# Two mixture layers around attention: 71 row tiles with spare rows by parity, and attention's first batch prepared in another order

### Which function is being tuned?

```python
def moe(x):                                    # x: 4096 rows of 256
    rn = (xf - mu) * rsqrt(var + EPS) * ln_gamma + ln_beta
    probs = softmax(rn @ gate_w.T)             # 8 experts
    rw, sel = top_k(probs, 2)
    h = gelu(einsum('nc,efc->enf', xf, w1))    # F = 512
    y = einsum('enf,ecf->enc', h, w2)
    return einsum('enc,ne->nc', y, comb)       # comb: rw at the 2 chosen experts

x = x + 0.5 * moe(layernorm(x))
x = x + attention(layernorm(x))   # B 8, T 512, 16 heads, D_K 16, D_V 64, causal softmax, Wq, Wk, Wv, Wo
x = x + 0.5 * moe(layernorm(x))
```

### What does the change do?

Tiles become 71. The spare rows become two sets of 128, taken by the parity of the tile, and an add no longer waits for its neighbour's landing where the next tile is past the last one used. After the first mixture SyncE, ScalarE, VectorE and TensorE wait only for the last tile's product, and start on attention's weights; x of the first batch is loaded from ScalarE's queue once all adds have landed; GpSimd still waits for the adds. The first batch's turns, q and k each have a PSUM bank of their own, and the second halves of q and k a staging buffer of their own (in ctx). In all batches q and k of heads 0 to 7 come first, their rows are stored and loaded back, and then those of heads 8 to 15. Staging buffers belong to q and to k, not to the halves.

```diff
-NS = N * TOPK // P + E
+NS = N * TOPK // P + E - 1
...
-ROWS = N + P
+ROWS = N + 2 * P
...
 class Moe, sync:
-        sp.dma_start(self.xf_d[SPARE:ROWS, :], c.zero_row[:]).then_inc(self.comb_stored, 16)
+        sp.dma_start(self.xf_d[SPARE:ROWS, :].rearrange("(b p) c -> p b c", p=P),
+                     c.zero_row[:].unsqueeze(1).to_broadcast([P, 2, XW])).then_inc(self.comb_stored, 16)
...
 class Moe, pool:
+        pool.iota(m.spare[:], pattern=[[0, (NS + 1) // 2], [P, 2]], base=N - MIDDLE, channel_multiplier=1,
+                  allow_small_or_imprecise_dtypes=True).then_inc(self.landed_counted, 1)
...
+    def wait_tiles(self, eng):
+        eng.wait_ge(self.y_done, NS)
+
     def wait_added(self, eng):
         for p in range(2):
-            eng.wait_ge(self.added[p], 16 * (NS // 2))
+            eng.wait_ge(self.added[p], 16 * ((NS + 1 - p) // 2))
...
 class Moe, route (wsel is the tile's expert, E where the tile is past the last one that is used):
-        do(dve.scalar_tensor_tensor(out=m.same[:, 0:NS - 1], in0=m.wsel[:, 0:NS - 1], scalar=float(E - 1),
-                                    in1=m.wsel[:, 1:NS], op0=ALU.min, op1=ALU.is_equal))
+        do(dve.tensor_tensor(m.same[:, 0:NS - 1], m.wsel[:, 0:NS - 1], m.wsel[:, 1:NS], ALU.is_equal))
+        do(dve.scalar_tensor_tensor(out=m.same[:, 0:NS - 1], in0=m.wsel[:, 1:NS], scalar=float(E),
+                                    in1=m.same[:, 0:NS - 1], op0=ALU.is_equal, op1=ALU.max))
...
-        do(dve.tensor_scalar(m.wsel[:], bank[3][:, 0:NS], 0.0, c.spare_row[:, 0:1], ALU.is_equal, ALU.mult))
+        do(dve.scalar_tensor_tensor(out=m.wsel[:], in0=bank[3][:, 0:NS], scalar=0.0, in1=m.spare[:, 0:NS],
+                                    op0=ALU.is_equal, op1=ALU.mult))
...
 steps_of_batch:
-        places[4][0], places[4][2] = ("qk", 1, 0, 1), ("qk", 1, 1, 0)
+        places[4][0], places[4][2] = ("qk", 1, 1, 0), ("qk", 1, 0, 1)
...
 def before_batches():
-    return [("load", 1), ("weights", 0), ("moments", 1), ("norm", 1), *[("turn_x", 1, k) for k in range(KC)],
-            *[("qk", 1, w, t) for w in range(2) for t in range(2)], *[("v", 1, i, 0) for i in range(TB - 1)]]
+    return [("weights", 0, 4), ("moments", 1), ("weights", 4, 6), ("norm", 1), ("weights", 6, W_CHUNKS),
+            *[("turn_x", 1, k) for k in range(KC)], *[("qk", 1, w, t) for t in range(2) for w in range(2)],
+            *[("v", 1, i, 0) for i in range(TB - 1)]]
...
+    def staging(self, b, w, t):
+
+        if isinstance(b, int) and b < 0 and t:
+            return [ct[:, w, :] for ct in self.ct]
+        return [x[:, 0:T] for x in self.staged[w]]
...
+    ALONE = KC + 4
+
+    def home(self, b, n):
+
+        return self.c.bank[n if isinstance(b, int) and b < 0 and n < self.ALONE else 7]
+
     def wait_bank_free(self, eng, b, n):
 
         number = self.before(self.used, b) + n
+        if isinstance(b, int) and b < 0 and n < self.ALONE:
+            number = KC if n >= KC else 0
...
     def act_weights(self, act):
         for n in range(W_CHUNKS):
+            if n == 2:
+                self.mixture.wait_added(act)
+                self.load_x(act, -1)
...
 class Attention, sync:
-        def load_rows(b):
-            for t in range(2):
-                sp.wait_ge(self.staged_out[t], 96 * (b + 2))
-            for g in range(NG):
+        def load_rows(b, t):
+            for w in range(2):
+                sp.wait_ge(self.staged_out[w][t], 48 * (b + 2))
+                sp.sem_inc(self.c.waited, 1)
+            for g in range(t * NG // 2, (t + 1) * NG // 2):
...
-                    store_rows(w, t)
-                    if w == 1 and t == 1:
-                        load_rows(b)
+                    store_rows(b, w, t)
+                    if w == 1:
+                        load_rows(b, t)
...
 class Attention, scalar:
-                    if w or not isinstance(b, int) or b >= 0:
-                        act.wait_ge(self.staged_out[t], 96 * (b + 1) + 48 * w)
-
-                    act.activation(m.staged[t][0][:, 0:T], bank, ACT.Copy, scale=SCALE[w]).then_inc(self.high_ready, 1)
+                    if not isinstance(b, int) or b >= 0:
+                        act.wait_ge(self.staged_out[w][1 - t], 48 * (b + 1 + t))
+                        act.wait_ge(self.staged_out[w][t], 48 * (b + 1))
+                    act.activation(m.staging(b, w, t)[0], bank, ACT.Copy, scale=SCALE[w]).then_inc(self.high_ready, 1)
...
 class Attention, tensor:
-        pe.wait_ge(self.w_lo, W_CHUNKS)
...
+                if isinstance(b, int) and b < 0 and n in (KC, self.ALONE):
+                    pe.wait_ge(self.w_lo, {KC: 2, self.ALONE: W_CHUNKS}[n])
...
 build, between the first mixture and attention:
         def _(sp):
-            after_first(sp)
+            first.wait_tiles(sp)
...
         def _(pool):
-            after_first(pool)
+            first.wait_added(pool)
...
         def _(act):
-            after_first(act)
+            first.wait_tiles(act)
...
         def _(dve):
-            after_first(dve)
+            first.wait_tiles(dve)
...
         def _(pe):
-            after_first(pe)
+            first.wait_tiles(pe)
```

More of the change, by code:

```diff
@@ L43 @@
 ROUND = 6
-assert (NS - 6) % ROUND == 0 and ROUND % XG == 0
+assert (NS - 5) % ROUND == 0 and ROUND % XG == 0
 STAGED = 3
@@ L108, in __init__ @@
         self.token = sb("token", [P, NT], F32)
-        self.spare_row = sb("spare_row", [P, 1], F32)
         self.zero_row = sb("zero_row", [P, XW], F32)
@@ L123, in __init__ @@
         self.waited = sem("waited")
-    CONSTS = 13
+    CONSTS = 12
     def sync(self, sp):
@@ L148, in pool @@
         c.did(pool.iota(self.token[:], pattern=[[P, NT]], base=-MIDDLE, channel_multiplier=1,
-                        allow_small_or_imprecise_dtypes=True))
-        c.did(pool.iota(self.spare_row[:], pattern=[[1, 1]], base=N - MIDDLE, channel_multiplier=1,
                         allow_small_or_imprecise_dtypes=True))
@@ L189, in __init__ @@
         self.ids = sb("ids", [P, NS], I32)
-        self.landed = sb("landed", [P, NS], I32)
+        self.landed = sb("landed", [P, NS + 1], I32)
         self.expert_of = sb("expert_of", [P, NS, E], F32)
@@ L227, in __init__ @@
             self.same = sb("same", [P, NS], F32)
+            self.spare = sb("spare", [P, NS + 1], F32)
             self.wsel = sb("wsel", [P, NS], F32)
@@ L309, in sync @@
         sp.wait_ge(c.const, c.CONSTS)
-        sp.dma_start(self.xf_d[SPARE:ROWS, :], c.zero_row[:]).then_inc(self.comb_stored, 16)
+        sp.dma_start(self.xf_d[SPARE:ROWS, :].rearrange("(b p) c -> p b c", p=P),
+                     c.zero_row[:].unsqueeze(1).to_broadcast([P, 2, XW])).then_inc(self.comb_stored, 16)
         for sum_d in self.sums:
-            sp.dma_start(sum_d[SPARE:ROWS, :], c.zero_row[:, 0:C]).then_inc(self.sum_started, 16)
+            sp.dma_start(sum_d[SPARE:ROWS, :].rearrange("(b p) c -> p b c", p=P),
+                         c.zero_row[:, 0:C].unsqueeze(1).to_broadcast([P, 2, C])).then_inc(self.sum_started, 16)
         rows = self.xf_d[0:N, :].rearrange("(t p) c -> p t c", p=P)
@@ L388, in low_parts @@
                     .then_inc(self.lo_done, 1)
-        pool.iota(m.landed[:], pattern=[[16, NS // 2], [0, 2]], base=16, channel_multiplier=0)\
+        pool.iota(m.landed[:], pattern=[[16, (NS + 1) // 2], [0, 2]], base=16, channel_multiplier=0)\
             .then_inc(self.landed_counted, 1)
+        pool.iota(m.spare[:], pattern=[[0, (NS + 1) // 2], [P, 2]], base=N - MIDDLE, channel_multiplier=1,
+                  allow_small_or_imprecise_dtypes=True).then_inc(self.landed_counted, 1)
         done = 0
@@ L423, in add @@
             elif len(self.sums) == 1:
-                landed = pool.value_load(m.landed[0:1, j - 1:j], min_val=16, max_val=16 * (NS // 2))
+                landed = pool.value_load(m.landed[0:1, j - 1:j], min_val=16, max_val=16 * ((NS + 1) // 2))
                 pool.wait_ge(self.added[1 - j % 2], landed)
@@ L549, in route @@
         do(dve.tensor_reduce(m.wsel[:], m.past[:], AX.X, ALU.add))
-        do(dve.scalar_tensor_tensor(out=m.same[:, 0:NS - 1], in0=m.wsel[:, 0:NS - 1], scalar=float(E - 1),
-                                    in1=m.wsel[:, 1:NS], op0=ALU.min, op1=ALU.is_equal))
-        dve.wait_ge(self.landed_counted, 1)
+        do(dve.tensor_tensor(m.same[:, 0:NS - 1], m.wsel[:, 0:NS - 1], m.wsel[:, 1:NS], ALU.is_equal))
+        do(dve.scalar_tensor_tensor(out=m.same[:, 0:NS - 1], in0=m.wsel[:, 1:NS], scalar=float(E),
+                                    in1=m.same[:, 0:NS - 1], op0=ALU.is_equal, op1=ALU.max))
+        dve.wait_ge(self.landed_counted, 2)
         do(dve.scalar_tensor_tensor(out=m.landed[:, 0:NS - 1], in0=m.same[:, 0:NS - 1], scalar=-16.0,
@@ L637, in rounds @@
             body(0, j, (j >= 0, j >= 1, True, j >= 2))
-        with eng.Fori(0, (NS - 6) // ROUND) as n:
+        with eng.Fori(0, (NS - 5) // ROUND) as n:
             for r in range(4, 4 + ROUND):
```

(55 more changed lines are left out.)

### What did one profiled run look like?

The page is one execution under the profiler, slowest core; times in us unless marked ns, Lnnn a source line. Parts: engine busy times, 40 slices in busy tenths (PEclk is TensorE's granted clock), DMA queues, the critical chain, the costliest instruction groups (busy, mean ns, idle before and its releaser), DMA issues.

```text
span 1521.2 us, 30315 instructions
## 1 busy us (share of the span) xinstructions
PE 1267.5 (83%) x8722; PEld 1044.3 (69%) x8723; DVE 919.8 (60%) x2313; ACT 727.7 (48%) x1870; POOL 756.7 (50%) x617
## 2 busy tenths in 40 slices
PE   2729999998158999989999999999865549999996
PEld 2718888887036677767677767777545438888885
DVE  6474444444317787777777787877737654444442
ACT  3433333333126666676666666666613343333332
POOL 7615677765104434434434344344418416777774
PEclk9999999999569999999999999999985559999998
DMA  8543444443361705234261607051016434444443
GB/s 283 167 129 58 71 76 75 74 73 58 90 154 37 165 7 136 44 101 78 73 106 41 138 9 154 17 134 33 1 37 193 128 118 66 75 77 74 74 74 46
DMA packets 95236, 134.71 MB, mean 89 GB/s; under 512 B 17360, under 2 KB 60880, under 8 KB 95184
## 3 DMA queue, kind: packets, MB, share of 16 engines
q1 hardware_dynamic: 62928, 78.94, 21.6%
q0 software_dynamic: 27648, 38.36, 15.6%
q10 hardware_dynamic: 4608, 16.78, 3.5%
HBM read 72.43 MB, written 61.61 MB: 88 GB/s over the span
## 4 chain that ended last, share of the span: by engine, by line
PE 63%; DVE 16%; ACT 7%; DMA 6%; issue 5%; POOL 2%; POOLq 0%; SPq 0%; ACTq 0%; DVEq 0%; PEldq 0%
PE psum L73 14%; PE psum L75 12%; PE psum L74 12%; PE psum L1289 6%; ACT p_rows L1096 5%; DVE negmax L1185 5%; PE psum L670 4%; PE psum L1301 4%; PE psum L1230 3%; PE psum L597 3%; PE psum L664 2%; PE psum L590 2%; PE psum L1238 2%; DVE p_rows L1120 1%; DMA x_after_first<-y,ids 1%
## 5 line engine op out<-in xcount | busy, mean ns | idle before, releaser
L1120 POOL TENSOR_SCALAR p_rows<-p_rows,factor 128x128 f32<-128x128 f32 (+3 forms) x256 | 274.0, 1088 | 421.3 <-DVE factor L1194 421.3
L1096 ACT ACTIVATE p_rows<-psum,negmax 128x512 f32<-128x512 f32 (+3 forms) x512 | 263.7, 534 | 132.3 <-DVE negmax L1185 132.3
L1185 DVE TENSOR_REDUCE negmax<-psum 128x1 f32<-128x512 f32 (+3 forms) x512 | 209.4, 482 | 52.6 <-PE psum L1238 52.6
L694 ACT ACTIVATE h<-psum 128x512 f32<-128x512 f32 x144 | 86.1, 598 | 322.6 <-PE psum L75 322.6
L720 DVE TENSOR_TENSOR xt_lo<-psum,xt_hi 128x256 fp32r<-128x256 f32 x144 | 61.2, 425 | 257.8 <-ACT xt_hi L698 254.6
L413 POOL DMA_INDIRECT xg<-moe_xf,ids x144 | 142.6, 990 | 125.2 <-issue 75.7
L1289 PE MATMUL psum<-ident,p_rows 128*128 128x128 f32 x1280 | 164.9, 277 | 26.0 <-ACT p_rows L1096 22.9
L1289 PEld LDWEIGHTS psum<-ident,p_rows 128*128 128x128 f32 x1280 | 146.1, 142 | 43.1 <-ACT p_rows L1096 22.6
L73 PE MATMUL psum<-w_hi,ht_lo 128*128 x576 | 173.3, 301 | 0.2
L74 PE MATMUL psum<-w_lo,ht_hi 128*128 x576 | 161.0, 279 | 0.0
L75 PE MATMUL psum<-w_hi,ht_hi 128*128 x576 | 160.4, 278 | 0.0
(11 more groups left out here) (165 smaller groups left out, 2818.6 us busy)
## 6 DMA issues: line engine op xcount, KB each, us to landing
staged<-in_w ACTq DMA_DIRECT2D x32, 512.0 KB, 3.7
q_rows<-q_rows_d SPq DMA_DIRECT2D x64, 192.0 KB, 8.1
k_rows<-k_rows_d SPq DMA_DIRECT2D x64, 192.0 KB, 8.6
moe_xf<-xf SPq DMA_DIRECT2D x16, 512.0 KB, 4.2
q_rows_d<-xn_or_qk SPq DMA_DIRECT2D x24, 256.0 KB
k_rows_d<-xn_or_qk SPq DMA_DIRECT2D x24, 256.0 KB
x_rows<-in_x SPq DMA_DIRECT2D x4, 1024.0 KB, 14.2
x_after_first<-x_rows SPq DMA_DIRECT2D x4, 1024.0 KB, 8.8
```

What stands on the lines that cost most here:

```text
L694: act.activation(m.h[p][:], hb[p][:], ACT.Gelu).then_inc(self.gelu_done, 1)
L1096: last = act.activation(m.rows_of(h)[:, IN_ROWS[i]:IN_ROWS[i] + (i + 1) * P], s[:, AT_QUERY[i]:AT_QUERY[i] + (i + 1) * P], ACT.Exp, bias=m ...
L1120: last = eng.tensor_scalar(m.rows_of(h)[:, cut], m.rows_of(h)[:, cut], m.factor[h % 2][:, i:i + 1], None, ALU.mult)
L1185: dve.tensor_reduce(m.negmax[:, i, h % GH:h % GH + 1], s[:, AT_QUERY[i]:AT_QUERY[i] + (i + 1) * P], AX.X, ALU.max, negate=True).then_inc(s ...
```

### How fast was the old version?

| | before |
|---|---|
| time, median (lowest to highest) | 1526.62 us (1519.29 to 1528.98) |
| profiled execution: time | 1523.02 us |
| profiled execution: span | 1521.2 us |
| mean granted TensorE clock | 0.933 of full speed |
| PE busy | 1267.5 us (83%) |
| DVE busy | 919.8 us (60%) |
| ACT busy | 727.7 us (48%) |
| POOL busy | 756.7 us (50%) |

### What happened to the run time?

Change in run time: -2.5%.

The changed kernel takes 1485.2 us (median of 4 runs, 1484.55 to 1491.64) against 1525.67 us for the kernel before (median of 4 runs, 1519.29 to 1528.98). The ratio is 0.9749, 95% interval 0.9707 to 0.9791: about 38 us less. The medians lie 40.5 us apart and the means 38.2 us, for one of the four runs of the changed kernel took 1491.64 us; I go by the ratio and by the spans. The profiled execution has a span of 1483.3 us against 1521.2 us, 37.9 us less, and a mean granted clock of 0.944 of full speed against 0.933.

The account below looks back on a forecast made before the run. Where the change acts, chains of DMA landings and hand-offs were taken as the limit, not TensorE. 31 us in the transition plus 11.5 us at the end, or 42 us less, gave 1484 us, between 1470 and 1501 us.

Parts of the forecast that it names:

- the adds end each mixture: First mixture's end: one tile less and overlapping adds bring the last landing near 377.5 us instead of 389 us, 11.5 us less.
- the chain to the first scores: Transition from first mixture to attention: x lands near 384 us, q starts near 394 us, first scores near 416 us, 31 us earlier.
- q and k of heads 0 to 7 ready for the stores: In the transition, before the first scores: both ready near 401.5 us.
- 7.3 us from there to the first fetch: In the transition: storing q and k takes the 7.3 us of before, ahead of the fetch's 6.8 us.
- the same 11.5 us: End of the kernel, second mixture's last adds: the saving of the first mixture's end again, 11.5 us.
- the steady batches keep their length: Attention's later batches: no change in length, since stores are far enough from the next use of a buffer.
- the strongest counter-case: Seven preparations inside batches: ScalarE waits for staging buffers, up to 7 us each, 49 us in all, giving 1533 us.

### Why was the prediction right, and where its sum was off?

The kernel became 38 us faster because nearly all that was changed lies on two serial chains: from the first mixture's last tiles to the first scores (31.6 of the 37.9 us between the two spans), and through the last adds at the end of the kernel (8.8 us), less 2.5 us lost in between. The forecast was 1484 us, by 31 us in the transition and 11.5 us at the end, 42 us in all; the median is 1485.2 us. That the time lies within about a microsecond is in part luck: by the spans the sum of 42 us was 4 us too large, and two of the misses inside it cancel; and it was taken from 1526.62 us, the median of the first three runs of a kernel whose runs scatter over 9.7 us.

Right: the adds end each mixture. The forecast had their last landing in the first mixture 11.5 us earlier, near 377.5 us; it came at 378.5 us, 10.6 us earlier. The 11.5 us are there where nothing is loaded beside the adds: in the kernel before with the mixture's part of the change alone, the last landing came 252.4 us after the first add instead of 263.9 us. With the adds made serial again and all else kept, the kernel took 1499.09 us, a ratio of 0.9843 to the kernel before instead of 0.9749; its span was 15.2 us longer than the changed kernel's (1498.5 against 1483.3 us). With the tile that is gone and the overlapping adds alone, on top of the kernel before, it took 1502.46 us against 1521.47 us, 19 us of the gain.

Right: the chain to the first scores. The forecast had x landed near 384 us, q near 394 us, the first scores near 416 us; measured 384.3, 393.1 and 415.3 us. Each part is on the path, as undoing it alone showed by the start of the first scores, each counted from the kernel's own first add: q and k no longer by halves 8.5 us later, overlapping adds undone 8.1 us, x's early load and statistics undone 4.0 us, early weights undone 3.3 us, own banks undone 3.3 us. These are 27.2 us of 31.6 us. The tile that is gone was not tried by itself; the parts overlap, so they needn't add up.

Two terms inside this chain were off, and cancelled. The forecast had q and k of heads 0 to 7 ready for the stores near 401.5 us, and 7.3 us from there to the first fetch, as before. They were ready at 399.49 us, 2.0 us sooner, but from there to the fetch at 408.81 us it took 9.3 us. Before, the last three stores found SyncE idle and were issued in 1.79 us (432.73 to 434.52 us); now they stand right behind q's three and take 4.4 us (399.49 to 403.89 us).

Mis-sized: the end of the kernel. The forecast took "the same 11.5 us" there; it is 8.8 us (257.9 to 249.1 us from first to last add). The second mixture had fewer serial adds to lose. Before, the last adds of the first mixture began at 362.79, 367.34, 371.92, 376.52, 380.77 and 385.32 us, five gaps of 4.3 to 4.6 us, 22.5 us; those of the second at 1493.89, 1497.29, 1501.80, 1506.14, 1510.57 and 1515.12 us, four such gaps after one of 3.40 us, 21.2 us. That is 1.3 us of the 2.7 us that are missing. Another 0.6 us is the last gap of the changed kernel, 3.42 us in the second mixture and 2.85 us in the first; the rest is spread. In four of the five other kernels that kept the overlap the second mixture's adds took 248.7 to 248.9 us, and 250.2 us in the fifth, so the term was worth about 9 us. I carried one mixture's count to the other without counting the gaps in its own timeline.

Wrong: "the steady batches keep their length". From the first scores to the second mixture's first add it is 2.5 us more. It isn't what the strongest counter-case named, ScalarE waiting for the staging buffers, which would have cost up to 49 us: the list of ScalarE's waits in the changed kernel has no such row, and the batches are as long with the old order and buffers (614.0 us from the first scores to the last v product) as with the new (614.6 us). In the kernel before and in the one with only the mixture's part this stretch takes 611.1 and 610.8 us. So the changed kernel loses 3.5 us there, and marks along the stretch, each counted from the kernel's own first scores, show where.

The first 1.3 us are the load of the exponential table. Before, it ran in idle time ahead of the wait for the first maxima:

```profile
442.29 1.28 ACT L1096 ACT_TABLE_LOAD   x1
```

Now it stands behind that wait, at 418.09 us, and the first exponential starts 4.07 us after the first scores (419.38 us) instead of 2.74 us (449.58 us). The trace shows what differs. Before, ScalarE waited for one thing there, and the exponential itself carried that wait, with the load ahead of it. The change moved ScalarE's wait for the split weights, `act.wait_ge(self.w_lo, W_CHUNKS)`, to just ahead of the first exponentials; two waits meet there now, the exponential carries the one for the weights, and the one for the maxima is an instruction of its own at 418.04 us, ahead of the load. No run puts this wait back, so the moved wait as the cause is argued and not tried.

The next 1.1 us are x of the second batch. SyncE issues it behind the stores and loads of the second halves, 15.1 us after the first scores (430.41 us) instead of 0.7 us (447.51 us), and VectorE, whose statistics of this x come ahead of the fifth head's maxima, waits for it:

```profile
430.41 0.43 SPq L1034 DMA_DIRECT2D x_rows<-x_after_first  x1
...
438.97 1.41 DVE L1187 BATCH_NORM_STATS2 a_stats<-x_rows 128x6 f32<-128x256 f32 x4 [2.63 <-DMA x_rows<-x_after_first]
```

Those maxima begin 25.7 us after the first scores (441.02 us), before it was 23.3 us (470.12 us). With q and k no longer by halves, x is issued 0.9 us after the first scores, VectorE doesn't wait for it, and they begin 24.6 us after, late by the table load alone. So the halves give 8.5 us ahead of the first scores and take back 1.1 us behind them.

The last 1.1 us are the granted clock. In the changed kernel it was at its lower level, 0.50, for 3.4 us from 621.8 us and again from 874.4 us, in the kernel before only once after the first batch and ahead of the last v product, from 818.8 us; the marks behind each such stretch come 1.1 us later. The change isn't shown to cause it: with x after the weights the clock fell once there, and the stretch lost 2.5 us instead of 3.5 us. After the last v product the changed kernel is 1.0 us faster to the second mixture, which leaves the 2.5 us.

Not seen ahead: the early weights load onto adds that wait for one another. With early weights but serial adds, the adds were 7.27 and 6.21 us apart instead of about 4.5 us, and x, which waits for the last of them, came 10.2 us later. The overlapping adds pay without the early weights, as the 19 us above show; no run had late weights and serial adds with the rest of the change, so what early weights alone would give or cost is open.

### What carries over to other kernels?

At a change of stage, follow the one chain from the last result to the first consumer and ask at every transfer what it waits for, not what it carries: here tiles past the last used one made adds wait for one another at 4.5 us each, at both ends where nothing else was left to do. When loads are started early to fill a drain, shorten the drain first, for the early loads share the DMA engines with it. An issuing queue is a resource as well: 12 stores held SyncE for 14 us (396.8 to 411.0 us with all of them ahead of the first fetch), while the four products that they store took 7.4 us (393.1 to 400.5 us in the changed kernel), and splitting them by first consumer gave the largest part of what the transition gained, 8.5 us. Look also at what then stands behind the second part in the same queue: here the next batch's x, which came late and took 1.1 us of it back.

### What did the runs show of the hardware?

- An indirect DMA that accumulates released the next instruction 3.7 us after its start when alone (385.32 to 389.04 us in the kernel before), and 6.6 us after it (371.48 to 378.09 us) beside loads of weights, in the kernel with serial adds and early weights. I hadn't expected an add of 128 rows to suffer as much from them.
- The load of ScalarE's table for the exponentials took 1.28 us in every kernel. The Trainium skill, page ScalarE: Activation LUTs, section What ACT_TABLE_LOAD costs, has 1283 ns for it; the traces agree. It adds a drain of about 1380 ns to each switch, 2.66 us in all; here the first exponential starts 1.29 us after the load does (418.09 and 419.38 us), so the load alone is what was paid. Where it falls depends on the program around it: in the kernel before and the one with the mixture's part alone it ran while ScalarE had nothing to do, and in the six others it came behind the wait for the first maxima, where the exponentials wait for it.
- The granted clock in attention's last stretch differs between runs of nearly the same program: 0.98 for 74 us and 0.90 for 79 us with 467 matmuls each. A difference of 5 us in attention's length came with that and with no difference in the work; marks of the trace ahead of such a stretch tell a change of 3 us, the total time doesn't. In the midst of attention, too, the granted clock fell to 0.50 for 3.4 us now and then, at different places in different kernels. In the changed kernel and the one before, a short stretch in which TensorE had little to do stood ahead of each such fall between the first batch and the last v product: it was busy for 1.33 and 1.34 of the 3.8 us before the falls at 621.8 and 874.4 us of the changed kernel, and for 1.46 before the one at 818.8 us of the kernel before.
